# P's blocks placed by DMA transfers of SP's queue instead of copies on ScalarE, images 0 to 13

## What was changed

For the images whose blocks are moved in the bodies 2 to 15 (images 0 to 13), the twelve copies on ScalarE are dropped and SP issues twelve SBUF to SBUF transfers instead, between its load of `x_planes` and its load of `x_rows`. Each transfer adds 16 to a new semaphore, `pt_moved`, and the waits of VectorE's transposes and of `values` go by it. ScalarE's wait on `o_ready` ahead of the placing (that `pt`'s buffer had been read) goes away in these bodies; `pt_done` now counts only the copies in `last`.

```diff
+        pt_moved = sem("pt_moved")
...
         PLACED = TR * 3
+        MOVED = PLACED * 16
...
+            def move_p(n, par):
+                if isinstance(n, int) and n == 2:
+                    sp.wait_ge(zeroed, 5)
+                sp.wait_ge(ptc_done, n * 2 - 2)
+                for row in range(TR):
+                    for rows, there, cols, to_rows, to_there, to_cols in p_blocks(row):
+                        sp.dma_start(pt[to_rows, par, to_there, to_cols], ptc[rows, there, cols]).then_inc(pt_moved, 16)
+
             def body(n, par, conv, attn, store, more):
                 if conv and (not isinstance(n, int) or n + 2 < B):
                     sp.wait_ge(ab_done, n * 2 + 2)
                     sp.wait_ge(fcge_done, n * 3 + 3)
                     load_planes(n + 2, par)
+                if store:
+                    move_p(n, par)
                 if attn and (not isinstance(n, int) or n + 1 < B):
                     sp.wait_ge(h_done, n * 2)
                     load_rows(n + 1, 1 - par)
...
             def values(n, hp, g):
...
-                    pe.wait_ge(pt_done, n * PLACED - 2 * PLACED)
+                    pe.wait_ge(pt_moved, n * MOVED - 2 * MOVED)
...
             def place_p(n, par, rows):
-                if isinstance(n, int) and n == 2:
-                    act.wait_ge(zeroed, 5)
                 act.wait_ge(ptc_done, n * 2 - 2)
-                if from_image(n, 4):
-                    act.wait_ge(o_ready, n * 2 - 6)
+                act.wait_ge(o_ready, n * 2 - 6)
...
                 if attn:
                     high_hid(n - 1, 1)
-                if store:
-                    place_p(n, par, (0, 1))
-                if store:
-                    place_p(n, par, (2, 3))
                 if more:
                     high_t(n + 1, 1 - par)
...
             def turn_p(n, g):
                 dve.wait_ge(pn_done, n * 2 + (g - 1))
                 if is_last(n):
-                    dve.wait_ge(pt_done, (n - 2) * PLACED + 6)
+                    dve.wait_ge(pt_done, 6)
                     dve.wait_ge(pt_dve_done, 6)
                 elif from_image(n, 2):
-                    dve.wait_ge(pt_done, n * PLACED - PLACED)
+                    dve.wait_ge(pt_moved, n * MOVED - MOVED)
```

More of the change, by code:

```diff
@@ L555, in last_attention @@
                 pe.wait_ge(z_done, n * 4 - 4)
-                pe.wait_ge(pt_done, (n - 2) * PLACED)
+                pe.wait_ge(pt_moved, (n - 2) * MOVED)
                 values(n, 1, 0)
@@ L580, in last_attention @@
                 pe.wait_ge(z_done, n * 4 - 2)
-                pe.wait_ge(pt_done, (n - 2) * PLACED + 6)
+                pe.wait_ge(pt_done, 6)
                 pe.wait_ge(pt_dve_done, 6)
@@ L590, in last_attention @@
                         pe.matmul(s_ps[:, 0, 0:S], whi[:, M_ORDER[0], 0, 0:P], thi[:, 0, 0, :], start=True, stop=True)
-                    pe.wait_ge(pt_done, (n - 2) * PLACED + 12 + 6 * g)
+                    pe.wait_ge(pt_done, 12 + 6 * g)
                     pe.wait_ge(pt_dve_done, 12 + 6 * g)
```

## What the kernel has to compute

```python
perceived = depthwise_conv3x3(x, w_perc) + b_perc        # 128 -> 384 channels
hid = gelu(einsum('bphw,dp->bdhw', perceived, w_up1) + b_up1)   # 256 channels
h = x + einsum('bdhw,cd->bchw', hid, w_up2) + b_up2
q, k, v = split(h @ w_qkv.T + b_qkv)
scores = stack([(q * shifted(k, dy, dx)).sum(-1) for dy, dx in 3x3]) / sqrt(128)
w = softmax(scores)                                      # nine keys per pixel
out = h + sum(w[i] * shifted(v, dy_i, dx_i) for i in range(9))
```

## Where the time went without the edit

| | |
|---|---|
| median of 3 runs | 400.46 us (400.41 to 400.77) |
| profiled execution | 400.41 us, its span 398.6 us |
| TensorE (PE) busy | 385.6 us, 97% of the span |
| VectorE (DVE) busy | 340.4 us, 85% |
| ScalarE (ACT) busy | 319.1 us, 80% |
| GpSimd (POOL) busy | 174.5 us, 44% |
| `pt<-ptc` copies on ACT, line 727 | 186 in all, 73.1 us, mean 393 ns |
| chain that ended last | PE 81%, DVE 11%, issue 3%, POOL 1%, ACT 1% |
| DMA queue q1 (SP's and the large transfers) | 10,640 packets, 28.20 MB, 20.5% of 16 engines' span |
| `out<-o_sb` stores, 256 KB each | 4.1 us median from issue to landing |
| granted clock of TensorE | 1.00 of full speed over the span, 0.99 in the last 34 us |

### Profiler output for the unedited kernel

One profiled execution on the slowest core, in us unless ns is written; L12 is line 12 of the kernel. 1 busy time (PEld: TensorE's weight loads), 2 busy tenths in 40 slices (PEclk: granted clock), 3 DMA queues, 4 the chain that ended last, 5 costly groups with the idle time before them and its releaser, 6 DMA issues.

```text
span 398.6 us, 10535 instructions
## 1 busy us (share of the span) xinstructions
PE 385.6 (97%) x3688; PEld 362.5 (91%) x3688; DVE 340.4 (85%) x924; ACT 319.1 (80%) x710; POOL 174.5 (44%) x154
## 2 busy tenths in 40 slices
PE   6999798999999999999999999999999999999994
PEld 4999697999999999999999999999999999999874
DVE  4999989888878988888898888888898888886785
ACT  6544579889797979979797997979798897978873
POOL 6737263635525263543516364451626354132110
PEclk9999999999999999999999999999999999999999
DMA  7320302105050130405031040504013030301013
GB/s 259 143 67 2 119 2 78 44 0 174 2 173 2 55 119 0 171 0 171 0 104 67 12 159 0 171 0 148 23 35 136 0 105 2 105 2 54 3 40 119
DMA packets 11513, 28.58 MB, mean 72 GB/s; under 512 B 2400, under 2 KB 3296, under 8 KB 11488
## 3 DMA queue, kind: packets, MB, share of 16 engines
q1 hardware_dynamic: 10640, 28.20, 20.5%
q10 hardware_dynamic: 848, 0.05, 0.1%
HBM read 19.86 MB, written 8.39 MB: 71 GB/s over the span
## 4 chain that ended last, share of the span: by engine, by line
PE 81%; DVE 11%; issue 3%; POOL 1%; ACT 1%; ACTq 1%; DVEq 0%; POOLq 0%
PE m_ps L464 44%; PE s_ps L542 9%; PE work L474 9%; PE work L516 6%; PE s_ps L525 5%; DVE t L857 3%; PE s_ps L508 2%; PE s_ps L511 2%; PE s_ps L509 2%; DVE ab L849 1%; PE work L542 1%; DVE s_ps L899 1%; POOL hid_lo L1210 1%; PE work L495 0%; DVE wlo L880 0%
## 5 line engine op out<-in xcount | busy, mean ns | idle before, releaser
L464 PE MATMUL m_ps<-thi,whi 128*128 128x248 f32 (+1 forms) x576 | 163.8, 284 | 0.3 <-DVE y L970 0.2
L464 PE MATMUL m_ps<-thi,wlo 128*128 128x248 f32 (+1 forms) x576 | 160.5, 279 | 0.0
L464 PE MATMUL m_ps<-tlo,whi 128*128 128x248 f32 (+1 forms) x576 | 159.2, 276 | 0.0
L464 PEld LDWEIGHTS m_ps<-thi,whi 128*128 128x128 f32 x576 | 108.2, 188 | 3.4 <-DVE y L970 0.4
L464 PEld LDWEIGHTS m_ps<-tlo,whi 128*128 128x128 f32 x576 | 109.0, 189 | 0.6
L464 PEld LDWEIGHTS m_ps<-thi,wlo 128*128 128x128 f32 x576 | 108.3, 188 | 0.0
L1210 POOL TENSOR_TENSOR hid_lo<-hid,hid_hi 128x1024 fp32r<-128x1024 f32 x30 | 72.5, 2415 | 22.3 <-ACT hid_hi L677 21.0
L727 ACT COPY pt<-ptc 32x256 f32<-32x256 f32 (+3 forms) x186 | 73.1, 393 | 5.5 <-DVE ptc L1024 1.0
L1187 POOL TENSOR_TENSOR fc<-xp 128x512 f32<-128x512 f32 x16 | 21.3, 1333 | 111.3 <-DVE tlo L864 109.3
L667 ACT ACTIVATE hid<-y,b1eff 128x1024 f32<-128x1024 f32 x31 | 35.7, 1151 | 37.5 <-DVE y L970 23.0
L741 ACT ACTIVATE p_sb<-p_sb,negmax 128x101 f32<-128x101 f32 x128 | 46.8, 369 | 7.4 <-DVE negmax L1005 7.3
(11 more groups left out here) (141 smaller groups left out, 777.4 us busy)
## 6 DMA issues: line engine op xcount, KB each, us to landing
xp<-x_planes SPq DMA_DIRECT2D x16, 640.0 KB, 5.2
xr<-x_rows SPq DMA_DIRECT2D x16, 512.0 KB, 4.0
out<-o_sb SPq DMA_DIRECT2D x28, 256.0 KB, 4.1
out<-y SPq DMA_DIRECT2D x3, 256.0 KB, 2.3
w1T<-w SPq DMA_DIRECT2D x1, 384.0 KB, 3.0
out<-y SPq DMA_DIRECT2D x2, 128.0 KB, 2.5
w2T<-w SPq DMA_DIRECT2D x1, 128.0 KB, 4.3
wqk_in<-w_qk SPq DMA_DIRECT2D x1, 128.0 KB, 4.3
```

The lines of the kernel that those rows point to most:

```text
L464: last = pe.matmul(m_ps[:, b, col + first:col + end], a[:, j, dy, half * P:(half + 1) * P], c[:, par, T_PLACE[j], first + by:end + by], st ...
```

## Expected

TensorE was taken to set the pace where the change acts, so only the filling of the pipeline could gain: 400.46 - 0.45 = 400.0 us, between 399.2 and 401.6.

## Timing with the edit

The kernel needs nearly the same time, 0.16% less.

The changed kernel takes 399.83 us (median of 18 runs, 399.76 to 400.19), the kernel before 400.49 us (median of 18, 400.41 to 400.77), measured side by side. The ratio is 0.9984, 95% interval 0.9977 to 0.9991: 0.66 us less.

The account below looks back on a forecast made before the run.

Parts of the forecast that it names:

- the steady bodies give nothing: Steady bodies: no matmul waits for what the copies delay, so nearly all their 5.07 us per image becomes ScalarE idle time.
- the start of the pipeline gives back half of TensorE's 1.0 us wait for h_hi: Pipeline filling, 50 to 75 us: h_hi stands behind the copies; about half of 1.0 us returns, 0.4 to 0.5 us.
- the tail changes nothing: End of the kernel: the tail keeps its own copies and changes nothing.
- the twelve transfers fit: Between transposes of successive images: issue 5.8 us plus landing 4.1 us, done after some 10 us of 19.8 us.
- The loads and stores behind them: SP's queue after the transfers: they start a few us later, each with most of an image's period in hand.
- The strongest way to a slower kernel: Thirteen images: 3,008 pieces at 0.123 us each make VectorE's transpose 7.4 us late, about 496 us; slower had chance 0.19.

## Review

### Why the prediction was right, and in which steps it was not

The change was forecast to gain about 0.45 us, to 400.0 us; it gained 0.66 us, to 399.83 us. The forecast was right in time partly by luck: it rested on one term that was too large, and left out another that made up for it. The measured outcome has two main causes, both small. 0.27 us come from ScalarE in body 2, the first body with copies and the only one whose copies held TensorE up: with the blocks moved by transfers in that body alone, TensorE's later work starts 0.3 us earlier for good, and with transfers everywhere else it does not move. 0.36 us come from the end of SP's program, and hang neither on P's blocks nor on ScalarE's load: the kernel before with twelve transfers of 32 x 4 bytes, whose data nobody reads, added to SP's program took 400.11 us against 400.44.

- That the steady bodies give nothing was right. TensorE is busy 25.00 of 25.00 us from 200 to 225 us before and after, while ScalarE falls from 21.64 to 15.37 us. (The copies were priced at 5.07 us per image, a row that takes in the pauses between them; ScalarE's busy time fell by 4.56 us per image, 63.9 in all and not 71, and nothing hung on it.) With the copies left in body 2 and dropped in thirteen others, TensorE's matmuls ran at their old times and its share of the gain was zero. ScalarE's spare time went into its own waits for VectorE: 42.6 us ahead of thi between 100 and 340 us, where the trace before has none.
- That the start of the pipeline gives back half of TensorE's 1.0 us wait for h_hi was right in mechanism and too large: 0.27 us and not 0.4 to 0.5. The first two products of a bank need h_hi, the third needs h_lo, which VectorE makes from h_hi, and VectorE does y first. VectorE had waited only 0.22 us for h_hi, and h_lo starts at 68.34 us in place of 68.61; so about those 0.22 us were to be had, and they could have been read from VectorE's timeline before the change. TensorE's wait moved on and is now 0.8 us for h_lo.
- That the tail changes nothing was the step that failed. Up to the last store it holds: VectorE's last addition is 0.26 us earlier, as TensorE is in body 3. Behind the last store SP needed 0.42 us from its last wait to the branch that ends its program, and 0.06 us after the change. With nothing moved and no copies it was 0.42 us again and the kernel took 400.28 us; with the copies in place and twelve small transfers more in SP's program it was 0.06. The prediction had no term for it, and the sum, 0.45 us for 0.66, came out near only because the other term was too large.
- That the twelve transfers fit was right with room to spare. They were priced at 0.48 us each to issue and cost 0.65 (7.83 us for twelve), so the term was 2 us too small, while the landing, taken as 4.1 us from a store of 256 KB, is 1.9 to 2.0 us for 32 KB. The two errors nearly cancel: 9.2 us against 9.9 forecast, of 19.8. The loads and stores behind them, forecast to start a few us later, start no later in the middle of the run (the stores at 205.37 us in place of 205.50); only in the last body with transfers does the last store start later, by about 3 us (363.3 us for 359.9), and nothing waits for it. With each block moved twice the time stayed at 399.83 us; with each moved three times the transposes of fourteen images waited 89.0 us in all for the transfers and the kernel took 482.11 us.
- The strongest way to a slower kernel, 0.123 us for each of 3,008 pieces of 128 bytes per image and a time of about 496 us, did not come about. The large queue's share of 16 engines' span rose from 20.5% of 398.6 us to 29.8% of 398.0 us for 44,800 packets more (3,008 for each of 14 images and 16 for each of 168 transfers): (0.298 x 398.0 - 0.205 x 398.6) x 16 / 44,800 = 0.013 us each. A mean over packets of 2.65 KB says little about small ones. The Trainium skill, "DMA: Bandwidth & Descriptors", section "Why small descriptors are slow (HBM only)", says that transfers from SBUF to SBUF do not suffer the penalty of small descriptors. This trace agrees only in part: each piece is cheap, but by the byte the pieces took 0.10 ns (0.013 us for 128 bytes) where the queue's mean packet before the change, nearly all of it to or from HBM, took 0.046 (0.123 us for 2.65 KB).

What SP does in the 0.36 us is not shown. The Trainium skill, "Runtime: NRT & Kernel Launch", section "Instruction fetch mechanics", says that instructions are streamed in blocks and that a taken branch to one outside the current window has to wait for its fetch. That would make the end depend on where it lies in the program, but no run here shows a fetch that SP waits for, and SP's program was made longer by transfers alone, so that its length and its number of transfers are not told apart. One thing in the traces goes with the long end: in both kernels that have it, the DMA queue that the profile calls "q14 instruction" moves a packet of 8 KB 0.9 and 0.6 us after the closing branch, and none of the six kernels with the short end has such a packet behind its last wait. None lies inside the 0.42 us, and which engine it is for is not shown.

### What to carry to other kernels

Before work is taken off an engine, find the bodies in which the bounding engine has idle time, and follow that idle time through every operand of the instructions behind it: the gain is about the smallest slack among them (here 0.22 us on VectorE), not the wait that the profile names (1.0 us). Work that a full pipeline hides can be put on a DMA queue for nothing as long as issue plus landing fits between the last write of the source and its next write, here up to 24 transfers of 32 KB in 19.8 us. And when a change of a few tenths of a microsecond is in question, compare the end of the program apart from the rest, since twelve more small transfers in SP's program, with every engine's work as it was, shortened it by 0.36 us.

### What the runs showed of the hardware that was not expected

- A transfer of 32 partitions x 8 x 128 bytes within SBUF took SP 0.65 us from issue to next issue (median, up to 36 in a row), 0.61 us of it in the instruction; loads and stores with long rows took 0.35 to 0.48. Transfers of 32 x 4 bytes took 0.59 us in the instruction (median), so it is not the number of pieces in a transfer that sets this.
- Single transfers took SP 1.1 to 1.9 us instead: 4 of 168 after the change, 8 of 336 with each block moved twice, 10 of 504 with each moved three times. All 22 overlap a 16 KB packet on the DMA queue that the profile calls "q8 instruction"; that the packet is the cause is not shown.
- The end of SP's program took 0.42 us in the two kernels without added transfers in its program, and 0.06 us in the changed kernel and in five others with them, whose transfers differed in place, number and content.
- About 40% of a window's DMA time (share 0.44, 103 GB/s) beside a full TensorE cost TensorE nothing that can be read: 25.00 of 25.00 us and the same 22.9 us for each image.
